# Four graph layers over one adjacency: embedding and output products with their side columns, and another order of first loads

## The chip, the cores and the metric

The kernel runs on one core of a Trainium2 chip. The metric is the device time of one execution in microseconds (us); before the change it is 1927.23 us, the median of three runs (1922.25 to 1927.78).

## The reference, cut to what matters

Node features `x` are 4096 x 128 and one adjacency `adj` is 4096 x 4096, all fp32. Four layers follow one another, each as `x = layernorm(x + layer(x, adj))`:

```
L0: msg = relu((adj @ x) @ W_msg.T + b_msg);  x1 = GRU cell(msg, x)
L1: h = exp0(log0(x) @ embed) (+) embed_bias;  neigh = exp0(adj @ log0(h))
    out = exp0(log0([x, neigh]) @ layer) (+) layer_bias
L2: alpha = softmax over adj != 0 of adj * s[None, :], s = x @ H_v;  out = alpha @ x
L3: three rounds v = mlp(adj @ u), u = mlp(adj @ v), of which five products are needed
```

`exp0`, `log0` and `(+)` are the hyperbolic maps: each scales a row by a function of its norm, so a row's factor can be put on behind a product. Of the L1 layer, `x @ embed`, `x @ layer[:128]` (the top part) and a few inner products of a row with fixed vectors (its sides) depend on a node alone; `neigh @ layer[128:]` (the bottom part) depends on the aggregation.

## The kernel before, in words

**Passes, blocks, chunks.** Every pass aggregates, for 8 blocks of 512 result nodes (`b`), over 8 chunks of 512 source nodes (`c`). A chunk is a 1 MB piece of the adjacency in one of eight places of `ring`. The passes are GRU (L0), HYPER (L1), ATTN (L2) and five MLP passes. TensorE multiplies chunks 0, 1 and 7 of GRU and HYPER as fp32 (eight passes of 512 columns each); of the other chunks ScalarE rounds a half into `adj_hi` (L936, `round_chunk`), VectorE subtracts it into `adj_lo` (`subtract_chunk`), and TensorE makes three products for each of four node tiles.

**Where a block's epilogue runs.** The order on each engine is written out by hand. TensorE runs the epilogue of block b in slots behind the chunks of block b + 1 (`slots`, L506): for GRU the message product behind chunk 0 (`gru_msg`), twelve passes of the gates behind chunk 1, the turn to node rows behind chunk 4, and behind chunk 7 `gru_embed`. The last GRU block takes slots 0 to 3 of the first HYPER block instead (`gru_tail`, L511).

**The embedding.** `gru_embed` (L448) makes, of each of four node tiles, a product of 128 columns with `embed` into one accumulator bank, one of 128 columns with the top part, and one of 4 columns with `side_w`. It first waits on `nodes_ready` of the block before, since VectorE's `lift_end` reads the embedding from the accumulator one block later.

**ScalarE in a GRU block** (L710): the copy `agg_pair` of the aggregation (L718), which `gru_msg` needs; a rounding; the tanh of the block before; gates; more roundings; `norms` (a root); two logarithms; then, behind the embedding, four squares with row sums, the copy of the sides, their root `y_root`, and four scaled copies of the top part.

**VectorE in a GRU block** (L1140 on): `lift_angle` of the block before (waits for its `y_root`), `adj_lo` of chunk 2, `lift_sum`, chunk 3, gates, chunks 4 and 5, the moments of the new rows, chunk 6, `gru_norm` (waits for ScalarE's `norms`), `norm_factors` (waits for the logarithms), `lift_end` of the block before, which writes `lifted`, the HYPER pass's operand.

**HYPER.** The first block reads `lifted` as it is, chunk by chunk, waiting on `nodes_ready` for each; chunk 7 is taken after two chunks of block 1 (`first_hyper`, L553). `hyper_out` (L463) makes, of the copy of a finished aggregation and its square, four sums of one column, four side products of two columns and four of 128 with the bottom part.

**First loads** (SP's queue, L347): 256 KB of nodes, chunk 0, the other 1.75 MB of nodes, chunk 1, all weights (1 MB), columns and rows, chunks 2 to 7, all of `xT` (2 MB). SP issues in order; a later chunk waits until its place in `ring` was used. Behind chunk 5 TensorE sums the weight columns (`centre_weights`), from which VectorE prepares the centred weights, the sides and then `x_lo`; block 1 of GRU waits for these.

## Time and profile before

| what | value |
|---|---|
| median of three runs (range) | 1927.23 us (1922.25 to 1927.78) |
| profiled execution | 1922.29 us, its span 1920.5 us |
| TensorE matmul busy (PE) | 1842.1 us, 96% |
| VectorE busy (DVE) | 1619.5 us, 84% |
| ScalarE busy (ACT) | 1349.7 us, 70% |
| transfers | 545.40 MB, mean 284 GB/s |
| mean granted clock of TensorE | 0.987 |

PE is TensorE's matmuls, PEld its weight loads. A row of a timeline gives the start, the time and the operation as output<-inputs with the count of merged instructions; behind it, in brackets, how long the engine was idle before and which instruction ended that. Starts of matmuls tell the pace, since they are pipelined. An fp32 product counts as two passes. L409, L1028, L1031 and L1034 are helpers that issue most instructions, so rows are told apart by their tiles: `acc` is an aggregation, `epi` any other product.

### The profile page before, as it was taken

To read this page: it belongs to the slowest core of one execution; us is meant where nothing else is said; L and a number is where in the kernel's file an instruction comes from. 1 tells how busy PE (TensorE), PEld (TensorE's weight loads), DVE (VectorE), ACT (ScalarE), POOL (GpSimd) and SP (SyncE) were. 2 spreads that over 40 slices of the span, in tenths; PEclk is the share of its full clock that TensorE was granted. 3 is DMA by queue.
4 is the path that set the end of the run, shared out by engine and by line. 5 is a ranking of instruction groups with operands and counts; after the bars stand their busy time and mean duration, and the time that the engine had idled before them with its cause. 6 is when DMAs were issued, how large, how long until landed. Compare 5 with 4: busy or idle time off the path is not lost.

```text
span 1920.5 us, 28499 instructions
## 1 busy us (share of the span) xinstructions
PE 1842.1 (96%) x9292; PEld 1454.9 (76%) x9292; DVE 1619.5 (84%) x2614; ACT 1349.7 (70%) x1632; POOL 0.8 (0%) x7
## 2 busy tenths in 40 slices
PE   7999999999959999999999999999999999999997
PEld 3565564667749999999788888888888888888885
DVE  1576675888889999998788888888889988889997
ACT  0564664877779988998677777777777777776774
POOL 0000000000000000000000000000000000000000
PEclk9999999999979999999999999999999999999998
DMA  9766665788825555555899999999999999999992
GB/s 395 290 239 242 218 233 205 288 303 311 299 87 198 189 186 189 182 188 185 291 343 341 341 347 346 341 341 343 341 343 341 341 344 341 342 347 349 353 354 103
DMA packets 75803, 545.40 MB, mean 284 GB/s; under 512 B 8544, under 2 KB 8544, under 8 KB 9824
## 3 DMA queue, kind: packets, MB, share of 16 engines
q1 hardware_dynamic: 75744, 544.58, 77.5%
q8 instruction: 41, 0.67, 0.1%
q14 instruction: 18, 0.15, 0.0%
HBM read 542.45 MB, written 2.10 MB: 284 GB/s over the span
## 4 chain that ended last, share of the span: by engine, by line
PE 70%; DVE 18%; issue 7%; ACT 2%; DMA 1%; DVEq 1%; SPq 0%; ACTq 0%
PE acc L409 59%; PE epi L409 11%; DVE ring L1028 6%; DVE adj_lo L1028 3%; DVE ring L1397 2%; DVE t L1034 1%; DVE work L1031 1%; DMA ring<-in_adj 1%; PE epi L621 1%; DVE sc L1028 1%; DVE stats L1048 0%; DVE x_gru L1031 0%; ACT t L741 0%; DVE t L1028 0%; DVE stats L1175 0%
## 5 line engine op out<-in xcount | busy, mean ns | idle before, releaser
L1028 DVE TENSOR_TENSOR adj_lo<-ring,adj_hi 128x1024 fp32r<-128x1024 f32 x780 | 902.5, 1218 | 137.4 <-ACT adj_hi L936 134.1
L936 ACT ACTIVATE adj_hi<-ring 128x1024 fp32r<-128x1024 f32 x780 | 771.8, 1050 | 106.2 <-PE acc L409 98.4
L409 PE MATMUL acc<-adj_hi,value_hi 128*128 128x512 f32 x1280 | 534.4, 418 | 4.4 <-DVE adj_lo L1028 4.4
L409 PE MATMUL acc<-adj_hi,value_lo 128*128 128x512 f32 x1280 | 501.1, 391 | 0.0
L409 PE MATMUL acc<-adj_lo,value_hi 128*128 128x512 f32 x1280 | 500.0, 391 | 0.0
L409 PEld LDWEIGHTS acc<-adj_hi,value_hi 128*128 128x128 f32 x1280 | 240.8, 188 | 71.3 <-DVE adj_lo L1028 15.5
L409 PEld LDWEIGHTS acc<-adj_lo,value_hi 128*128 128x128 f32 x1280 | 240.9, 188 | 66.4 <-issue 18.7
L409 PEld LDWEIGHTS acc<-adj_hi,value_lo 128*128 128x128 f32 x1280 | 240.6, 188 | 51.3
L871 ACT ACTIVATE ring<-ring,minus_max 128x2048 f32<-128x2048 f32 x64 | 128.3, 2005 | 29.8 <-DVE minus_max L1397 28.8
L1028 DVE TENSOR_TENSOR ring<-ring,xT 128x1536 f32<-128x1536 f32 (+2 forms) x65 | 146.5, 2254 | 2.2 <-ACT work L881 2.0
L409 PE MATMUL acc<-x_gru,pair 128*128 128x128 f32 x1024 | 126.4, 279 | 12.7 <-ACT pair L900 12.5
L1397 DVE CUSTOM_DVE_ANT_0 ring<-ring,work 128x4096 f32<-128x4096 f32 x31 | 137.2, 4425 | 1.1
L621 PE MATMUL epi<-ident,ring 128*128 128x128 f32 x1024 | 132.1, 275 | 4.9 <-ACT ring L871 4.9
L409 PEld LDWEIGHTS acc<-x_gru,pair 128*128 128x128 f32 x1024 | 120.3, 194 | 15.8 <-ACT pair L900 15.8
L409 PE MATMUL acc<-ring,x_in 128*128 128x512 f32 x232 | 110.3, 623 | 12.6 <-DMA ring<-in_adj 9.6
L621 PEld LDWEIGHTS epi<-ident,ring 128*128 128x128 f32 x1024 | 117.5, 143 | 5.2 <-ACT ring L871 5.2
L913 ACT ACTIVATE agg_pair<-acc 128x512 f32 (+1 forms) x40 | 23.8, 596 | 119.9 <-PE acc L409 119.9
L409 PE MATMUL acc<-ring,lifted 128*128 128x512 f32 x232 | 102.7, 593 | 0.0
L409 PEld LDWEIGHTS acc<-ring,x_in 128*128 128x128 f32 x232 | 45.3, 200 | 66.1 <-issue 61.9
L1034 DVE SCALAR_TENSOR_TENSOR t<-t 128x512 f32<-128x512 f32 x128 | 87.8, 686 | 7.4 <-ACT t L920 5.7
L920 ACT ACTIVATE t<-epi,cols 128x512 f32<-128x512 f32 x80 | 54.5, 681 | 41.3 <-PE epi L409 41.3
L409 PEld LDWEIGHTS acc<-ring,lifted 128*128 128x128 f32 x232 | 43.3, 190 | 48.4 <-issue 47.8
(187 smaller groups left out, 1978.5 us busy)
## 6 DMA issues: line engine op xcount, KB each, us to landing
ring<-in_adj SPq DMA_DIRECT2D x448, 1024.0 KB, 4.8
ring<-in_adj_rows SPq DMA_DIRECT2D x64, 1024.0 KB, 5.1
xT<-in_x_feats SPq DMA_DIRECT2D x1, 2048.0 KB, 25.9
out<-x_gru SPq DMA_DIRECT2D x8, 256.0 KB, 5.3
x_in<-in_x_nodes SPq DMA_DIRECT2D x1, 1792.0 KB, 9.0
w<-in_weights SPq DMA_DIRECT2D x1, 1024.0 KB, 13.0
brow<-in_rows SPq DMA_DIRECT2D x1, 320.0 KB, 13.3
x_in<-in_x_nodes SPq DMA_DIRECT2D x1, 256.0 KB, 3.1
```

The source lines that it names most:

```text
L409: return nc.tensor.matmul(o, lhsT, rhs, start=start, stop=stop)
L621: last = nc.tensor.transpose(bank_of[:, i % QT * P:(i % QT + 1) * P], row[:, j * P:(j + 1) * P], ident[:, :])
L871: nc.scalar.activation(half, half, ACT.Exp, bias=minus_max[:, k:k + 1], scale=-1.0, accum_out=half_sum[:, b % 2, h, k:k + 1])\
L913: nc.scalar.activation(aggT[:, :], acc[:, b % 2, :], ACT.Copy).then_inc(agg_copied, 1)
L920: nc.scalar.activation(t[2 + k][:, :], e[k][:, :], ACT.Identity, bias=cols[:, c:c + 1]).then_inc(hidden_lin, 1)
L936: nc.scalar.activation(adj_hi[hi_buffer(p, c, h)][:, :, :], ring[:, c, part, :], ACT.Copy).then_inc(hi_ready, 1)
L1028: return v.tensor_tensor(o, a, b, op)
L1031: return v.tensor_scalar(o, a, s1, s2, op0, *([op1] if op1 is not None else []))
L1034: return v.scalar_tensor_tensor(o, a, s, b, op0, op1, **how)
L1397: v.tensor_tensor_reduce(out=row, in0=row, in1=mask[k], scale=1.0, scalar=HIGHEST, op0=ALU.add, op1=ALU.min, accum_out=minus_max[:, k:k + ...
```

## The change

The sides get a place among the weights, behind `embed` and the top part, so that these 260 columns lie side by side, and two more columns ahead of the bottom part (130). `gru_embed` makes one product of 260 columns for each node tile, each into a bank of its own (banks 1 to 4), and moves from slot 7 to slot 5; its wait on `nodes_ready` goes. ScalarE copies the embedding's rows into `lifted`, and `lift_end` scales them there; `norms`, the root of the squares and the logarithms come behind the embedding; VectorE's `lift_angle` moves to the end of its own block. `hyper_out` makes one product of 130 columns for each tile. The nodes load chunk by chunk ahead of their adjacency chunk; the parameters come behind chunk 2 without the MLP weights, then the first 512 columns of `xT`, block 1's chunks 0 to 2, and the rest.

```diff
@@ -62,7 +62,11 @@
...
-SIDES = 4
+SIDES, OUT_SIDES = 4, 2
+
+PARAMS_AT, FEATS_AT = 2, 3
+
+OWN_WIDTH, OUT_WIDTH = 2 * P + SIDES, OUT_SIDES + P
...
 ACT_STAGES, DVE_STAGES = {1: 0, 3: 1, 5: 2, 7: 3}, {3: 0, 5: 1, 7: 2}
-(W_MSG, W_IH, W_HH, W_EMBED, W_TOP, W_BOT, W_UV, W_VU, W_ALL) = (0, 1, 4, 7, 8, 9, 10, 13, 16)
+(W_MSG, W_IH, W_HH, W_EMBED, W_TOP, W_SIDE, W_BOT, W_UV, W_VU,
+ W_ALL) = (0, 1, 4, 7, 8, 9, 10, 11, 14, 17)
 (C_MSG, C_IH, C_HH, C_UV, C_VU, C_HV, C_ALL) = (0, 1, 4, 7, 9, 11, 12)
@@ -207,6 +208,15 @@
         x_lo = over("x_lo", x_in_at, TILES, F)
         result = x_gru
         w = sb("w", W_ALL, P)
+        flat_w = w[:, :, :].rearrange("p k f -> p (k f)")
+
+        own_w = flat_w[:, W_EMBED * P:W_EMBED * P + OWN_WIDTH]
+        out_w = flat_w[:, W_BOT * P - OUT_SIDES:W_BOT * P + P]
+
+        def side_column(k):
+            at = W_SIDE * P + (k if k < SIDES else P - OUT_SIDES + k - SIDES)
+            return flat_w[:, at:at + 1]
+
         cols = sb("cols", C_ALL)
         bias_rz = sb("bias_rz", 2)
         brow = sb("brow", R_ALL, F)
@@ -265,15 +274,16 @@
         bank_pair = [epi[:, 2 * i:2 * i + 2, :].rearrange("p h w -> p (h w)")
                      for i in range(TURN_BANKS)]
-        def y_bank(b):
-
-            return e[1] if last_of_gru(b) else e[5]
+        own = epi[:, 1:1 + QT, 0:OWN_WIDTH]
+        near = epi[:, 0:QT, 0:OUT_WIDTH]
+        SCORE_BANK, SUM_BANK = e[4], e[5]
         adj_loaded = [sem(f"adj_loaded{c}") for c in range(CHUNKS)]
         adj_used = sem("adj_used")
         params_loaded = sem("params_loaded")
-        first_nodes_loaded, nodes_loaded = sem("first_nodes_loaded"), sem("nodes_loaded")
-        feats_loaded = sem("feats_loaded")
+        nodes_loaded = [sem(f"nodes_loaded{c}") for c in range(CHUNKS)]
+        first_feats_loaded, feats_loaded = sem("first_feats_loaded"), sem("feats_loaded")
+        last_weights_loaded = sem("last_weights_loaded")
         consts_ready = sem("consts_ready")
         bias_ready = sem("bias_ready")
         columns_summed = sem("columns_summed")
@@ -344,17 +354,23 @@
                              adj_rows[b, c // 2, :, c % 2, :]).then_inc(adj_loaded[c], 16)
-            sp.dma_start(x_in[:, 0:QT, :], x_nodes[:, 0:QT, :]).then_inc(first_nodes_loaded, 16)
             for c in range(CHUNKS):
+                tiles = slice(c * QT, (c + 1) * QT)
+                sp.dma_start(x_in[:, tiles, :], x_nodes[:, tiles, :]).then_inc(nodes_loaded[c], 16)
                 load(0, 0, c, first=True)
-                if c == 0:
-                    sp.dma_start(x_in[:, QT:, :], x_nodes[:, QT:, :]).then_inc(nodes_loaded, 16)
-                if c == 1:
-                    sp.dma_start(w[:, :, :], weights).then_inc(params_loaded, 16)
+                if c == PARAMS_AT:
+                    sp.dma_start(w[:, 0:W_UV, :], weights[:, 0:W_UV, :]).then_inc(params_loaded, 16)
                     sp.dma_start(cols[:, :], columns).then_inc(params_loaded, 16)
                     sp.dma_start(brow[:, :, :].rearrange("p r f -> p (r f)"),
                                  rows.to_broadcast([P, R_ALL * F])).then_inc(params_loaded, 16)
-            sp.dma_start(xT[:, :], x_feats).then_inc(feats_loaded, 16)
+            sp.dma_start(xT[:, 0:BW], x_feats[:, 0:BW]).then_inc(first_feats_loaded, 16)
+            for c in range(CHUNKS):
+                load(1, 1, c)
+                if c == FEATS_AT:
+                    sp.dma_start(xT[:, BW:], x_feats[:, BW:]).then_inc(feats_loaded, 16)
+                    sp.dma_start(w[:, W_UV:, :],
+                                 weights[:, W_UV:, :]).then_inc(last_weights_loaded, 16)
+
             def load_first_hyper():
                 base = HYPER * BLOCKS
@@ -448,36 +464,24 @@
             def gru_embed(b):
                 pe.wait_ge(dve_part, b + 1)
-
-                if not last_of_gru(b) and (not isinstance(b, int) or b > 0):
-                    pe.wait_ge(nodes_ready, b)
-                for k, o in ((W_EMBED, y_bank(b)), (W_TOP, e[2])):
-                    for q in range(QT):
-                        s = slice(q * P, (q + 1) * P)
-                        mm(o[:, s], t[3][:, s], weight(k))
-                for q in range(QT):
-                    last = mm(e[3][:, q * SIDES:(q + 1) * SIDES], t[3][:, q * P:(q + 1) * P],
-                              side_w[:, 0:SIDES])
+                for q in range(QT):
+                    last = mm(own[:, q, :], t[3][:, q * P:(q + 1) * P], own_w)
                 last.then_inc(mm_done, 1)
             def hyper_out(b):
                 pe.wait_ge(agg_copied, b + (BLOCKS + 1))
                 for q in range(QT):
-                    last = mm(e[3][:, q:q + 1], sqT[:, q * P:(q + 1) * P], ones[:, 0:1])
+                    last = mm(SUM_BANK[:, q:q + 1], sqT[:, q * P:(q + 1) * P], ones[:, 0:1])
                 last.then_inc(near_summed, 1)
                 for q in range(QT):
-                    at = QT + 2 * q
-                    mm(e[1][:, at:at + 2], aggT[:, q * P:(q + 1) * P], side_w[:, SIDES:])
-                for q in range(QT):
-                    s = slice(q * P, (q + 1) * P)
-                    last = mm(e[0][:, s], aggT[:, s], weight(W_BOT))
+                    last = mm(near[:, q, :], aggT[:, q * P:(q + 1) * P], out_w)
                 last.then_inc(mm_done, 1)
             def hyper_score(b):
                 pe.wait_ge(score_made, b + 1)
                 for q in range(QT):
-                    last = mm(e[2][:, q * P:(q + 1) * P],
+                    last = mm(SCORE_BANK[:, q * P:(q + 1) * P],
                               score[:, q:q + 1].to_broadcast([P, P]),
                               ident[:, :])
                 last.then_inc(score_turned, 1)
@@ -503,7 +507,7 @@
                 return {0: first, 2: second, 4: third}
-            slots = [{0: gru_msg, 1: gru_gates, 4: gru_turn, 7: gru_embed},
+            slots = [{0: gru_msg, 1: gru_gates, 4: gru_turn, 5: gru_embed},
                      {0: hyper_out}, {}]
             slots += [mlp_slots(r) for r in range(ROUNDS)]
@@ -546,8 +550,8 @@
                         if p:
                             pe.wait_ge(nodes_ready, (p - 1) * BLOCKS + c + 1)
-                        elif c < 2:
-                            pe.wait_ge((first_nodes_loaded, nodes_loaded)[c], 16)
+                        else:
+                            pe.wait_ge(nodes_loaded[c], 16)
                     aggregate_chunk(p, value, b, bank, c)
             def first_hyper():
@@ -671,13 +675,16 @@
                     pe.wait_ge(params_loaded, 48)
                     pe.wait_ge(consts_ready, 2)
-                    pe.wait_ge(feats_loaded, 16)
+                    pe.wait_ge(first_feats_loaded, 16)
                     pe.wait_ge(bias_ready, 1)
                     pe.wait_ge(x_hi_ready, len(split_chunks(GRU)))
                     pe.wait_ge(x_lo_ready, len(split_chunks(GRU)))
                 if p == GRU:
                     one(1, 1)
+
+                    pe.wait_ge(feats_loaded, 16)
+                    pe.wait_ge(last_weights_loaded, 16)
                 if p < ATTN:
                     one(2, 0)
                 with pe.Fori(1 if p < ATTN else 0, (BLOCKS - 2) // 2) as i:
@@ -734,22 +741,22 @@
                                      bias=cols[:, C_IH + 2:C_IH + 3]).then_inc(gate_new, 1)
                 round_at(5)
                 round_at(6)
-                norms(b)
-                log_pair(b)
                 act.wait_ge(mm_done, mm_before(GRU, b) + 4)
-                for q in range(QT):
-                    last = nc.scalar.activation(t[0][:, q * P:(q + 1) * P], y_bank(b)[:, q * P:(q + 1) * P],
+                nc.scalar.activation(lifted[:, bass.ds(b * QT, QT), :], own[:, :, 0:P], ACT.Copy)
+                for q in range(QT):
+                    last = nc.scalar.activation(t[0][:, q * P:(q + 1) * P], own[:, q, 0:P],
                                                 ACT.Square, accum_out=y_sq[:, q:q + 1])
                 last.then_inc(y_squared, 1)
                 sides = side[:, bass.ds(b, 1), :, :].rearrange("p b k q -> p (b k) q")
-                nc.scalar.activation(sides, e[3][:, 0:QT * SIDES].rearrange("p (q k) -> p k q", q=QT),
-                                     ACT.Copy)
+                nc.scalar.activation(sides, own[:, :, 2 * P:].rearrange("p q k -> p k q"), ACT.Copy)
+                norms(b)
                 act.wait_ge(y_squared, b + 1)
                 nc.scalar.activation(y_root[:, :], y_sq[:, :], ACT.Sqrt).then_inc(y_root_ready, 1)
+                log_pair(b)
                 act.wait_ge(ln_out, b + 1)
                 for q in range(QT):
                     last = nc.scalar.activation(top_part[:, bass.ds(b * QT + q, 1), :],
-                                                e[2][:, q * P:(q + 1) * P].unsqueeze(1), ACT.Copy,
+                                                own[:, q, P:2 * P].unsqueeze(1), ACT.Copy,
                                                 scale=row[5][:, q:q + 1])
                 last.then_inc(top_copied, 1)
@@ -947,8 +954,8 @@
                 return lambda c: mlp(r, b, ACT_STAGES[c]) if c in ACT_STAGES else None
-            act.wait_ge(nodes_loaded, 16)
             for m, c in enumerate(split_chunks(GRU)):
+                act.wait_ge(nodes_loaded[c], 16)
                 nc.scalar.activation(x_hi[:, m, :, :], x_in[:, c * QT:(c + 1) * QT, :],
                                      ACT.Copy).then_inc(x_hi_ready, 1)
             act.wait_ge(params_loaded, 48)
@@ -1141,8 +1148,6 @@
                 feats = xT[:, bass.ds(b * BW, BW)]
-                if lifting is not None:
-                    lift_angle(lifting)
                 subtract_at(b, 2, splitting)
                 if lifting is not None:
@@ -1166,6 +1171,7 @@
                 subtract_at(b, 6, splitting)
                 gru_norm(b)
                 norm_factors(b)
+                lift_angle(b)
                 if lifting is not None:
                     lift_end(lifting)
@@ -1232,7 +1238,7 @@
                 then(tt(alpha, wide[FACTOR][:, 0, :], A, ALU.mult))
                 then(tt(tiles(bias_part), per_feature(R_EMBED), per_row(beta), ALU.mult))
                 for q in range(QT):
-                    last = stt(at(lifted, b)[:, q, :], tiles(y_bank(b))[:, q, :], alpha[:, q:q + 1],
+                    last = stt(at(lifted, b)[:, q, :], at(lifted, b)[:, q, :], alpha[:, q:q + 1],
                                tiles(bias_part)[:, q, :], ALU.mult, ALU.add)
                 last.then_inc(nodes_ready, 1)
@@ -1242,7 +1248,7 @@
                 nm, beta, nb, Rs, Hs = row[17:22]
-                agg_sides = e[1][:, QT:3 * QT].rearrange("p (q k) -> p k q", k=2)
+                agg_sides = near[:, :, 0:OUT_SIDES].rearrange("p q k -> p k q")
                 own = side[:, bass.ds(b, 1), :, :].rearrange("p b k q -> p (b k) q")
                 dve.wait_ge(near_ready, b + 1)
@@ -1251,7 +1257,7 @@
                 dve.wait_ge(top_copied, b + 1)
                 dve.wait_ge(mm_done, mm_before(HYPER, b) + 1)
                 for q in range(QT):
-                    last = stt(tiles(t[0])[:, q, :], tiles(e[0])[:, q, :], beta[:, q:q + 1],
+                    last = stt(tiles(t[0])[:, q, :], near[:, q, OUT_SIDES:], beta[:, q:q + 1],
                                at(top_part, b)[:, q, :], ALU.mult, ALU.add)
                 last.then_inc(y_made, 1)
@@ -1522,13 +1528,13 @@
                 tt(at(x_lo, c), at(x_in, c), x_hi[:, m, :, :].bitcast(FP32),
                    ALU.subtract).then_inc(x_lo_ready, 1)
             gru(0)
+            dve.wait_ge(feats_loaded, 16)
             with dve.Fori(1, BLOCKS - 1) as b:
                 steps.restart()
                 gru(b, b - 1)
             steps.restart()
             gru(BLOCKS - 1, BLOCKS - 2, splitting=False)
             steps.restart()
-            lift_angle(BLOCKS - 1)
             lift_sum(BLOCKS - 1)
             v.tensor_copy(norm_in[:, 0:2, :], norm_out[:, 0:2, :]).then_inc(norms_asked, 1)
             dve.wait_ge(norms_ready, BLOCKS + 1)
@@ -1594,7 +1600,7 @@
     xs = a(x)
     weights = np.concatenate(
         [a(L0_gnn_W_msg).T, a(L0_gnn_W_ih).T, a(L0_gnn_W_hh).T, a(L1_gnn_embed),
-         a(L1_gnn_layer)[:F], a(L1_gnn_layer)[F:], a(L3_gnn_uv_W1), a(L3_gnn_uv_W2),
+         a(L1_gnn_layer)[:F], np.zeros((F, P), np.float32), a(L1_gnn_layer)[F:], a(L3_gnn_uv_W1), a(L3_gnn_uv_W2),
          a(L3_gnn_uv_W3), a(L3_gnn_vu_W1), a(L3_gnn_vu_W2), a(L3_gnn_vu_W3)], axis=1)
     columns = np.stack(
```

## Rows read from the trace of the kernel before

**Rows 1.** The chain of waits over the whole span: its shares by engine.
```profile
PE 70%; DVE 18%; issue 7%; ACT 2%; DMA 1%; DVEq 1%; SPq 0%; ACTq 0%
```
**Rows 2.** Waits of TensorE, 0 to 350 us: total us, times, longest.
```profile
PE epi L409 <- ACT agg_pair L718: 5.5, 7, 0.8
PE acc L409 <- DVE adj_lo L1028: 5.0, 7, 0.7
PE epi L409 <- DVE lifted L1034: 4.4, 6, 0.7
```
**Rows 3.** Timeline of TensorE, 157 to 196 us: start, us, operation, count [idle before].
```profile
159.25 3.60 PE L409 MATMUL acc<-ring,x_in 128*128 128x512 f32 x8
162.68 1.02 PE L409 MATMUL epi<-t,w 128*128 128x512 f32 x2
...
179.03 0.39 PE L409 MATMUL acc<-adj_hi,x_lo 128*128 128x512 f32 x1
180.16 0.50 PE L409 MATMUL acc<-adj_hi,x_hi 128*128 128x512 f32 x1 [0.74 <-DVE adj_lo L1028]
...
183.05 3.59 PE L409 MATMUL acc<-ring,x_in 128*128 128x512 f32 x8
187.34 2.02 PE L409 MATMUL epi<-w,t 128*128 128x128 f32 x16 [0.70 <-DVE lifted L1034]
...
190.01 3.68 PE L409 MATMUL acc<-ring,x_in 128*128 128x512 f32 x8
194.48 1.13 PE L409 MATMUL epi<-agg_pair,w 128*128 128x512 f32 x2 [0.78 <-ACT agg_pair L718]
```
**Rows 4.** Timeline of ScalarE, 157 to 196 us.
```profile
183.24 0.30 ACT L765 ACTIVATE logs<-clipped,ones 128x8 f32<-128x8 f32 x1 [2.71 <-DVE clipped L1031]
...
190.19 0.28 ACT L741 ACTIVATE t<-epi 128x128 f32<-128x128 f32 x1 [6.46 <-PE epi L409]
...
191.41 1.28 ACT L748 ACT_TABLE_LOAD   x1
...
193.81 0.61 ACT L718 ACTIVATE agg_pair<-acc 128x512 f32 x1
```
**Rows 5.** Timeline of VectorE, 157 to 196 us.
```profile
156.89 0.17 DVE L1028 TENSOR_TENSOR side<-side,sc 128x12 f32 x1 [5.89 <-ACT y_root L748]
...
181.15 0.17 DVE L1193 RECIPROCAL sc<-norm_out 128x4 f32<-128x4 f32 x1
```
**Rows 6.** Timeline of TensorE, 0 to 60 us.
```profile
6.52 6.48 PE L409 MATMUL acc<-ring,x_in 128*128 128x512 f32 x8 [6.52 <-DMA ring<-in_adj]
...
19.79 16.98 PE L409 MATMUL acc<-ring,x_in 128*128 128x512 f32 x32 [2.81 <-DMA ring<-in_adj]
36.61 0.59 PE L409 MATMUL epi<-w,ones 128*128 128x256 f32 x2
...
47.30 3.67 PE L409 MATMUL acc<-ring,x_in 128*128 128x512 f32 x8 [3.00 <-DVE x_lo L1028]
```
**Rows 7.** Stretches: length, busy us (count) by engine, PEclk, DMA share, GB/s.
```profile
18.00:20.00 2.00, 0.21 (x1) 0.21 (x2) 0.00 (x0) 0.00 (x0) 0.00 (x0) 0.75 0.99 418
...
44.00:46.00 2.00, 0.30 (x1) 0.00 (x0) 2.00 (x4) 0.60 (x1) 0.00 (x0) 1.00 1.04 434
```
**Rows 8.** Timeline of TensorE, 296 to 372 us.
```profile
321.93 1.95 PE L409 MATMUL epi<-w,t 128*128 128x128 f32 x16
...
324.53 20.85 PE L409 MATMUL acc<-ring,lifted 128*128 128x512 f32 x48
```
**Rows 9.** Timeline of TensorE, 363 to 420 us.
```profile
370.13 1.05 PE L409 MATMUL epi<-ones,agg_pair 128*128 128x1 f32 x8 [1.50 <-ACT agg_pair L780]
...
398.89 1.03 PE L409 MATMUL epi<-side_w,agg_pair 128*128 128x2 f32 x8
399.78 1.14 PE L409 MATMUL epi<-w,agg_pair 128*128 128x128 f32 x8
```
**Rows 10.** Costliest groups of the page: count, busy us, mean ns, idle before.
```profile
L936 ACT ACTIVATE adj_hi<-ring 128x1024 fp32r<-128x1024 f32 x780 | 771.8, 1050 | 106.2 <-PE acc L409 98.4
```

More of the change, by code:

```diff
@@ L149, in first_hyper_used @@
     return CHUNKS + c + (0 if c < HYPER_AHEAD else 1)
-def last_of_gru(b):
-    return isinstance(b, int) and b == BLOCKS - 1
 def in_pass(b):
@@ L216, in build @@
         score = sb("score", QT)
-        side_w = sb("side_w", SIDES + 2)
         side = sb("side", BLOCKS, SIDES, QT)
@@ L372, in _ @@
                     load_first_hyper()
-                with sp.Fori({GRU: 1, HYPER: 2}.get(p, 0), BLOCKS) as b:
+                with sp.Fori({GRU: 2, HYPER: 2}.get(p, 0), BLOCKS) as b:
                     for c in range(CHUNKS):
@@ L790, in hyper_near @@
                 act.wait_ge(near_summed, b + 1)
-                nc.scalar.activation(near_norm[:, :], e[3][:, 0:QT],
+                nc.scalar.activation(near_norm[:, :], SUM_BANK[:, 0:QT],
                                      ACT.Sqrt).then_inc(near_rooted, 1)
@@ L827, in hyper_row @@
                 act.wait_ge(score_turned, b + 1)
-                nc.scalar.activation(score_row[:, bass.ds(b * BW, BW)], e[2][:, :],
+                nc.scalar.activation(score_row[:, bass.ds(b * BW, BW)], SCORE_BANK[:, :],
                                      ACT.Identity, scale=-1.0).then_inc(score_ready, 1)
@@ L1502, in _ @@
                      -1.0 / F, w[:, W_EMBED:W_TOP + 1, :], ALU.mult, ALU.add))
-            stt(side_w[:, 2:3], e[5][:, 2 * P:2 * P + 1], -1.0 / F, cols[:, C_HV:C_HV + 1],
+            stt(side_column(2), e[5][:, 2 * P:2 * P + 1], -1.0 / F, cols[:, C_HV:C_HV + 1],
                 ALU.mult, ALU.add)
@@ L1506, in _ @@
                                    4: (W_BOT, R_LAYER), 5: (W_BOT, R_HV)}.items():
-                dot(side_w[:, k:k + 1], w[:, weight, :], brow[:, r, :])
+                dot(side_column(k), w[:, weight, :], brow[:, r, :])
             dot(score_sums[:, 1:2], brow[:, R_LAYER, :], brow[:, R_HV, :])
@@ L1515, in _ @@
             dve.wait_ge(bias_ready, 1)
-            dve.wait_ge(feats_loaded, 16)
+            dve.wait_ge(first_feats_loaded, 16)
             steps.restart()
```

## The prediction

> **What bounds the kernel now.** I read the chain of waits first. Its shares [rows 1] say that TensorE holds 70% of the path to the end, VectorE 18%, transfers 1%. So time comes out only where TensorE works or stands still, and the next question is where it stands still while the changed code runs, the GRU pass (0 to about 325 us) and the HYPER pass after it. The waits of TensorE up to 350 us [rows 2] name three stalls that come back in every GRU block: for `agg_pair` (the copy of a finished aggregation, 7 times), for `adj_lo` (7 times), for `lifted` (6 times). The timeline of TensorE over one block [rows 3] shows where each sits: before chunk 6 (`adj_lo`), after chunk 7 and before the embedding (`lifted`), after chunk 0 of the next block and before the message product (`agg_pair`). The same timeline gives the normal price of an fp32 chunk, 162.68 - 159.25 = 3.43 us for eight passes of 512 columns, or 0.84 ns a column. ScalarE and VectorE over that block [rows 4, 5] show why the last stall exists: the embedding ends at 190.0, ScalarE then squares, copies, loads a table, takes a root and scales, and only behind all that copies the aggregation at 193.81. VectorE itself stood idle for 5.89 us waiting for that root. The start is read in a timeline of its own [rows 6] and in its clock [rows 7].
>
> **The embedding as one product, at slot 5 (eight blocks).** Before, a node tile has three fp32 products of 128, 128 and 4 columns; the 24 passes take 190.01 - 187.34 = 2.67 us [rows 3], 2.60 where nothing waits (324.53 - 321.93, [rows 8]). After, it has two passes of 260 columns: 8 x 260 x 0.84 ns = 1.75 us. No row shows 260 columns; 0.84 ns a column comes from 512 and is the nearest. From above, a pass could cost as much as one of 512 (8 x 0.43 = 3.43 us). I take 1.75: 0.9 saved a block.
>
> At slot 5 the product stands between chunk 5 and chunk 6. Its own wait (`dve_part`) was already passed by the turn at slot 4. The stall for `adj_lo` is 180.16 - 179.03 less one step of 0.23, that is 0.90; VectorE makes that `adj_lo` on its own schedule, so 1.75 us of embedding covers it: 0.90 saved. The wait on `nodes_ready` goes because ScalarE now copies the rows from the accumulator into `lifted`, and VectorE scales them there; the stall it made is 187.34 - 183.05 - 3.43 = 0.86. The third, 194.48 - 190.01 - 3.43 = 1.04, goes if ScalarE is free when chunk 7 ends or within 3.43 us of it.
>
> What is queued behind the moved wait: on ScalarE, `norms(b)` now stands behind the embedding, the row copy, the four squares and the sides. Counted from the end of the embedding: 0.2 to start, the added copy 0.6 (as the copy at 193.81), squares and sides 191.41 - 190.19 = 1.2, a table load 1.28, the root: VectorE gets its norms 3.35 us later. Then clip to logarithm 183.24 - 181.15 = 2.1, two logarithms 0.5, four scaled copies as four squares (1.1), and the aggregation copy (0.6) can end at about 7.7 us [rows 4, 5]. TensorE needs it after chunks 6, 7 and 0: 12 passes of 0.23, then 3.43 twice, 9.6 us. Margin 1.9 us. VectorE waits for the norms with nothing before it (its idle time moves there from the root), then runs 187.34 - 181.15 = 6.2 us to the end of `lift_end`, with the moved `lift_angle` (five steps of 0.17, [rows 5]) in between: done at 10.4. Its next work, `adj_lo` of the next block's chunk 2, needs ScalarE's rounding, which cannot be ready before the message (two passes, 0.9) and a rounding of 1.05 [rows 10] behind those 9.6: 11.5. Margin 1.1, and `adj_lo` has more slack behind it (the fourth rival). One of ScalarE's four table loads a block goes too, since both roots now share one. So nothing new is late, and a full period loses 0.94 + 0.90 + 0.86 + 1.04 = 3.7 us. There are six: 22.4. The first block has no `lifted` wait before its embedding and saves 0.9 + 0.9 = 1.8; its `agg_pair` stall is in the six.
>
> **The last GRU block.** Its embedding runs at slot 3, inside the first HYPER block. It saves 0.85 there and 1.04 at its message. But `lift_end` of block 6, which chunk 6 of HYPER waits for, is now queued on VectorE behind block 7's norms, so behind ScalarE's copies: by the chain above 10.4 us after the embedding, where TensorE arrives after two chunks, 6.9 us. New stall 3.5 us. Block 7's own `lift_end` comes some 7.5 us after that, and TensorE has three chunks (10.3 us) before it is needed: no second stall. Net -1.6 us. Bounds: none of that stall (VectorE faster than the sum) to 7 us (TensorE's clock falls in it, below).
>
> **The output product with its sides.** In a HYPER block the eight passes of 2 columns go, 399.78 - 398.89 = 0.89 us [rows 9]; 130 columns instead of 128 cost 8 x 2 x 0.84 ns, nothing. TensorE has no wait in a steady block there, so six blocks save 5.3 us. Block 0's product stood behind a 1.50 us wait at 370.13 for the next copy, which transfers and rounding set; its saving is likely eaten there. Block 7's has no next block behind it, and no row shows what waits for it: 0 to 0.9. Both count 0 (1.8 together at most).
>
> **First loads.** TensorE starts at 6.52 on the same two transfers as before; its first eight passes take 6.48 [rows 6]. The 1.75 MB of remaining nodes no longer stand ahead of chunk 1, nor 1 MB of weights ahead of chunk 2; the wait for chunk 2 ends at 19.79 now, and in it the clock fell towards 1.2 GHz (0.75 of full speed in the slice 18 to 20, [rows 7]). At the 418 to 434 GB/s of those slices a chunk with its nodes (1.31 MB) lands every 3.1 us, the parameters (1.05 MB) cost 2.5 once, behind chunk 2: chunk 3 lands near 18.4, TensorE is there at 6.52 + 6.48 + 2 x 3.43 = 19.9. So it runs on without a gap: column sums after six chunks at 30.2 instead of 36.61. From there VectorE's preparation sets block 1's start, 47.30 - 36.61 = 10.7 us later: 40.9, with TensorE waiting 3.3 us as it now waits 3.00. The first 512 columns of `xT` land by 32, before VectorE needs them. Gain 6.4; I take 6.0 for the eight more issues. Block 1's loads follow at once, its chunk 3 by about 48, needed at 57. The waits for the rest of `xT` and the last weights are passed by then.
> Seven node loads of 256 KB replace one of 1.75 MB. "DMA: Bandwidth & Descriptors" of the Trainium skill (section Bandwidth) advises batches of at least 1 MiB and gives 78% of peak there, 32% at 64 KB, for transfers issued alone. If the queue ran so at each small load, by an estimate from that page at half rate (0.6 us each), chunk 5 would land 1 us late and the gain be 5.0.
>
> **Sum**: 6.0 + 1.8 + 22.4 - 1.6 + 5.3 = 33.9 us. The profiled execution took 1922.29 us (span 1920.5): 1888.4. The median of three runs is 4.9 above it, the lowest agrees with it; I forecast 1889.
>
> **Rivals.**
> First: the new queue on ScalarE is late. The margin of 1.9 us is small against a chain of several handovers between two engines. If it slips 4.1 us, 2.2 more than that, an `agg_pair` stall of 2.2 takes the place of today's: six periods keep 1.5 instead of 3.7, so 1889 + 13 = 1902. For it: ScalarE's copies read accumulator banks in four pieces, which no row shows. Against: it loses a table load.
> Second: the clock. The wait of 2.81 us before 19.79 came with a fall, and the 32 passes behind it took 16.98 us, 3.3 more than four chunks at 3.43; the wait of 3.00 before 47.30 came with none (1.00 in 44 to 46, [rows 7]). Two waits of 3.3 and 3.5 us stand in the new kernel. At 3.3 us each, both make it 1896.
> Third: the wide product saves nothing, at 3.43 us a block: 8 x 1.7 = 13.4 more, 1902. Against: eight passes of 4 columns and sixteen of 128 now take 2.6 us, so a pass has a floor near 0.11 us, and one of 260 columns lies far above it.
> Fourth, slower: VectorE's chain `norms`, logarithm, `lift_angle`, `lift_end` becomes the loop's length, because `adj_lo` for the next block stands behind it. Place: before chunk 2 of every block. TensorE gets there 9.6 us, a message, a chunk and the twelve gate passes (0.9 + 3.4 + 5.2) after the embedding, 19.1; the chain with a first `adj_lo` ends at 10.4 + 1.2. It decides from 7.5 us of slip. At 14 us (each of its four changes of engine 3.5 us dearer) seven blocks lose 6.5 each, 45: 1934. No row shows such a price.
>
> **How the numbers follow.** Forecast 0.72, 1882 to 1897 alone; late ScalarE 0.11; clock 0.09; dear product 0.04; slower 0.02; the rest is smaller losses of several kinds. The range 1880 to 1902 takes in the rivals that stay faster. A measurement of this kernel can tell 0.3% (6 us) from no change: faster 0.96, same 0.02, slower 0.02.
>
> **What would show it.** Passes of 260 columns 0.22 us apart; none of the three stalls in a GRU block and a period of about 32.5 us; VectorE's long wait on `norm_out` rather than `y_root`; a stall of about 3.5 us before a chunk on `lifted`, behind the last embedding; block 1 starting near 41; HYPER blocks of 26.9. It is wrong if an `agg_pair` stall remains, if chunk 1 or 2 still waits for transfers, or if the six periods shorten by less than 2 us each.

## The result, and the profile after

The changed kernel takes 1893.92 us (median of four runs, 1889.09 to 1894.74) against 1925.28 us of the kernel before (four runs, 1922.25 to 1927.78): a ratio of 0.9839, 95% interval 0.982 to 0.9857. The forecast was 1889. The profiled execution took 1893.99 us with a span of 1892.2, which is 28.3 less than 1920.5; the steps of the forecast added up to 33.9.

First the chain of waits of the changed kernel, its shares by engine: TensorE holds 77% instead of 70 [rows 1], so even more of the time is TensorE's.

```profile
PE 77%; DVE 14%; issue 5%; ACT 2%; DMA 1%; DVEq 0%; SPq 0%; ACTq 0%
```

The waits of TensorE in the changed kernel, 0 to 350 us (in total, times, longest):

```profile
PE acc L425 <- DMA ring<-in_adj: 8.1, 2, 6.6
PE acc L425 <- DVE lifted L1041: 3.3, 1, 3.3
PE acc L425 <- DVE x_lo L1035: 3.0, 1, 3.0
PE epi L425 <- ACT agg_pair L787: 2.2, 1, 2.2
PE epi L449 <- DVE t L1035: 1.8, 1, 1.8
```

The three stalls that came back in every GRU block [rows 2] are gone; what is left comes once each. Over one block, the timeline of TensorE (131 to 180 us) shows the new order: the embedding behind chunk 5; chunk 6 of the block; its chunk 7 and chunk 0 of the next block, both fp32, as 16 passes without a gap; the message; chunk 1; the gates.

```profile
132.64 1.91 PE L425 MATMUL epi<-w,t 128*128 128x260 f32 x8
...
137.16 7.03 PE L425 MATMUL acc<-ring,x_in 128*128 128x512 f32 x16
144.02 1.02 PE L425 MATMUL epi<-agg_pair,w 128*128 128x512 f32 x2
144.88 3.60 PE L425 MATMUL acc<-ring,x_in 128*128 128x512 f32 x8
...
176.30 1.02 PE L425 MATMUL epi<-agg_pair,w 128*128 128x512 f32 x2
```

From message to message it is 176.30 - 144.02 = 32.28 us, where it was 194.48 - 158.28 = 36.20. The row at 194.48 is in [rows 3]; the message one block earlier stands in the same timeline of the kernel before:

```profile
158.28 1.12 PE L409 MATMUL epi<-agg_pair,w 128*128 128x512 f32 x2 [0.79 <-ACT agg_pair L718]
```

ScalarE and VectorE in the same block of the changed kernel:

```profile
136.40 1.28 ACT L766 ACT_TABLE_LOAD   x1
...
141.43 0.61 ACT L725 ACTIVATE agg_pair<-acc 128x512 f32 x1
```
```profile
143.89 1.16 DVE L1041 SCALAR_TENSOR_TENSOR lifted<-lifted,sc,work 128x128 f32 x4 [0.17 <-DVE work L1035]
146.75 2.36 DVE L1035 TENSOR_TENSOR adj_lo<-ring,adj_hi 128x1024 fp32r<-128x1024 f32 x2 [1.71 <-ACT adj_hi L943]
...
170.22 0.18 DVE L1199 RECIPROCAL sc<-norm_out 128x4 f32<-128x4 f32 x1 [3.35 <-ACT norm_out L766]
```

The copy ends at 142.04 and TensorE needs it at 144.02: the margin is 2.0 us. VectorE's long wait is now the one for `norm_out`, 3.35 instead of 5.89 for the root [rows 5]. `lift_end` ends at 145.05, and VectorE then still waits 1.71 for ScalarE, so it does not set the loop.

The start, the last embedding's surroundings and the first HYPER blocks on TensorE's timeline (chunks there are 8 passes):

```profile
6.64 12.94 PE L425 MATMUL acc<-ring,x_in 128*128 128x512 f32 x24 [6.64 <-DMA ring<-in_adj]
21.01 10.54 PE L425 MATMUL acc<-ring,x_in 128*128 128x512 f32 x24 [1.42 <-DMA ring<-in_adj]
31.38 0.59 PE L425 MATMUL epi<-w,ones 128*128 128x256 f32 x2
...
42.06 5.37 PE L425 MATMUL acc<-ring,x_in 128*128 128x512 f32 x8 [2.99 <-DVE x_lo L1035]
47.27 1.02 PE L425 MATMUL epi<-agg_pair,w 128*128 128x512 f32 x2
...
291.84 1.92 PE L425 MATMUL epi<-w,t 128*128 128x260 f32 x8
293.60 7.03 PE L425 MATMUL acc<-ring,lifted 128*128 128x512 f32 x16
303.88 15.70 PE L425 MATMUL acc<-ring,lifted 128*128 128x512 f32 x32 [3.25 <-DVE lifted L1041]
...
344.21 1.05 PE L425 MATMUL epi<-ones,agg_pair 128*128 128x1 f32 x8 [2.23 <-ACT agg_pair L787]
...
346.18 5.21 PE L425 MATMUL acc<-ring,lifted 128*128 128x512 f32 x8
```

Behind each of the three waits the passes are slow: 5.37 instead of 3.67 for a chunk [rows 6], 15.70 instead of 13.72 for four (4 x 3.43), 5.21 instead of 3.60. Stretches of the same kernel show why (length, then busy time of each engine, granted clock, share and speed of transfers): the clock stands near 0.5, which is the lower of its two levels, 1.2 GHz (0.76 where only a part of the stretch is slow).

```profile
42.00:44.00 2.00, 1.94 (x3) 0.94 (x4) 0.00 (x0) 0.00 (x0) 0.00 (x0) 0.55 1.00 425
...
304.00:306.00 2.00, 2.00 (x4) 0.89 (x5) 1.83 (x16) 0.00 (x0) 0.00 (x0) 0.76 0.35 143
346.00:348.00 2.00, 2.00 (x6) 0.97 (x5) 2.00 (x3) 1.97 (x3) 0.00 (x0) 0.50 0.40 160
```

How far the changed kernel is ahead at the same point of TensorE's work, and what each stretch gave:

| point | before | after | ahead | stretch | forecast |
|---|---|---|---|---|---|
| block 1 begins | 47.30 | 42.06 | 5.24 | +5.24 | +6.0 |
| its message | 50.80 | 47.27 | 3.53 | -1.71 (clock) | 0 |
| next message | 85.87 | 79.50 | 6.37 | +2.84 | +1.8 |
| last message, six periods on | 303.08 | 273.09 | 29.99 | +23.62 | +22.4 |
| behind the last embedding | 324.53 | 293.60 | 30.93 | +0.94 | +1.9 |
| first HYPER product | 347.99 | 322.19 | 25.80 | -3.25 stall, -1.98 clock, +0.10 | -3.5 |
| last HYPER product | 534.39 | 505.74 | 28.65 | +4.45, -1.6 (clock) | +5.3 |
| end of the span | 1920.5 | 1892.2 | 28.3 | -0.35 | 0 |

(The forecast's 1.9 in the fifth line contains 1.04 for a message wait that this table has in the lines above it.)

### The profile page after: what moved, and what is told of

It is laid out like the page before. It is cut to its first block, busy times and chain, and to the rows that moved or that the text cites. A ratio compares the mean times of both kernels' runs of the same rounds, so it can differ in the third digit from the quotient of the medians.

```text
span 1892.2 us, 28111 instructions
## 1 busy us (share of the span) xinstructions
PE 1825.3 (96%) x9100; PEld 1441.1 (76%) x9100; DVE 1620.9 (86%) x2614; ACT 1342.8 (71%) x1632; POOL 0.8 (0%) x7
## 4 chain that ended last, share of the span: by engine, by line
PE 77%; DVE 14%; issue 5%; ACT 2%; DMA 1%; DVEq 0%; SPq 0%; ACTq 0%
PE acc L425 66%; PE epi L425 10%; DVE ring L1035 6%; DVE ring L1403 2%; DVE work L1038 1%; DVE t L1041 1%; DMA ring<-in_adj 1%; PE epi L625 1%; ACT adj_hi L943 0%; DVE stats L1055 0%; DVE adj_lo L1035 0%; DVE sc L1035 0%; DVE lifted L1038 0%; DVE t L1035 0%; DMA ring<-in_adj_rows 0%
## 5 line engine op out<-in xcount | busy, mean ns | idle before, releaser
L425 PE MATMUL acc<-x_gru,pair 128*128 128x128 f32 x1024 | 126.0, 278 | 12.5 <-ACT pair L907 12.3
```

The source lines that it names most:

```text
L425: return nc.tensor.matmul(o, lhsT, rhs, start=start, stop=stop)
```

## The experiments

Four undo or vary a part of the change, three take away one of the waits that are left, and the last puts four of them together. Ratios are against runs of the kernel before on the same chip.

**The embedding back at slot 7**, all else as changed:

```diff
-            slots = [{0: gru_msg, 1: gru_gates, 4: gru_turn, 5: gru_embed},
+            slots = [{0: gru_msg, 1: gru_gates, 4: gru_turn, 7: gru_embed},
```

> The changed kernel with one edit: the embedding back at slot 7, behind chunk 7. My theory: the place carries the gain, since everything that ScalarE has to do between the embedding and the next aggregation copy (7.6 us in the changed kernel's trace) then fits only behind one chunk, 3.43 us. So a stall for agg_pair of about 4.2 us comes back in each of seven GRU blocks and the 0.9 us stall for adj_lo before chunk 6 with it: period 37.4 us instead of 32.27, span about 1892 + 36 = 1928, no faster than the kernel before. Rival: the product in one piece and the rows kept aside carry the gain, the place is worth only the 0.9 us cover: period 33.2, span about 1898.

Measured: 1948.29 us (1945.33 to 1949.13), ratio 1.0105 (1.0067 to 1.0142), 1% slower than the kernel before. Its waits of TensorE, 0 to 350 us, and its timeline at one message:

```profile
PE epi L425 <- ACT agg_pair L725: 28.6, 7, 4.1
...
PE acc L425 <- DVE adj_lo L1035: 5.1, 7, 0.8
```
```profile
166.25 2.07 PE L425 MATMUL epi<-agg_pair,w 128*128 128x512 f32 x2 [4.10 <-ACT agg_pair L725]
168.11 4.11 PE L425 MATMUL acc<-ring,x_in 128*128 128x512 f32 x8
```

The messages of the seven blocks run from 85.50 to 324.82: six periods of 39.04 to 40.56 us, 39.9 on average, where the theory had 37.4. The wait for the copy is 4.0 to 4.1 us, seven times, and the old `adj_lo` stall is back. ScalarE's longer queue behind the embedding is what makes the 4.1: at slot 5 TensorE has chunks 6, 7 and 0 between embedding and message, which hide it, and at slot 7 only chunk 0. So, with ScalarE's new order, the place of the product carries the gain of the periods, and the rival (the width carries it) fell. No run has ScalarE's old order with the new product, so what the place is worth without that longer queue stays open. The kernel is 20 us slower than the theory's time, and the rows say why: behind each wait the message takes 2.07 instead of 1.02 and the chunk is slow too, so that from message to gates it is 172.06 - 166.25 = 5.81 us here and 133.00 - 125.69 = 7.31 one block earlier, where the changed kernel has 4.30. Over the seven blocks that is 1.5 to 3.0 us each, 16.5 together.

**The products apart again** (three for the embedding, two for the output), at slot 5:

```diff
-                for q in range(QT):
-                    last = mm(own[:, q, :], t[3][:, q * P:(q + 1) * P], own_w)
+                for at, width in ((0, P), (P, P), (2 * P, SIDES)):
+                    for q in range(QT):
+                        last = mm(own[:, q, at:at + width], t[3][:, q * P:(q + 1) * P],
+                                  own_w[:, at:at + width])
...
-                    last = mm(near[:, q, :], aggT[:, q * P:(q + 1) * P], out_w)
+                    mm(near[:, q, 0:OUT_SIDES], aggT[:, q * P:(q + 1) * P], out_w[:, 0:OUT_SIDES])
+                for q in range(QT):
+                    last = mm(near[:, q, OUT_SIDES:], aggT[:, q * P:(q + 1) * P],
+                              out_w[:, OUT_SIDES:])
```

> The changed kernel with one edit: the embedding and the output product again as separate products (128, 128 and 4 columns; 2 and 128 columns), in the same banks and slots. My theory: TensorE is the bound in both passes, so each block pays its passes: 0.87 us in eight GRU blocks (the 1.75 us of the wide product against 2.6) and 0.89 in six HYPER blocks, 12 us in all, span about 1904. Rival: the waits behind it (ScalarE's copies in GRU, transfers in HYPER) take most of it, and the difference stays under 4 us.

Measured: 1906.49 us (1905.49 to 1912.83), ratio 0.9908 (0.9875 to 0.994); its span of 1904.7 is 12.5 over that of the changed kernel. The period is 33.2 us (messages at 112.69, 145.88 and 179.07), 0.9 more than with one product. No new wait stands in the GRU blocks. So the two wide products are worth about 12.5 us of the 28, and in GRU all of that is TensorE's own passes.

**The old order of loads**, with the rest of the change:

```diff
...
-                tiles = slice(c * QT, (c + 1) * QT)
-                sp.dma_start(x_in[:, tiles, :], x_nodes[:, tiles, :]).then_inc(nodes_loaded[c], 16)
                 load(0, 0, c, first=True)
-                if c == PARAMS_AT:
...
+                if c == 0:
+                    sp.dma_start(x_in[:, QT:, :], x_nodes[:, QT:, :]).then_inc(nodes_loaded, 16)
+                if c == 1:
...
-                load(1, 1, c)
...
```

> The changed kernel with the first loads in the order of the kernel before. My theory: block 1 starts at 47.3 instead of 42.06, and with the clock as in the kernel before (no fall behind that wait) its message product at 50.8 instead of 47.27, so 3.5 us more, span about 1896. Rival: the earlier loads are worth the whole 5.2 us between the starts (then the clock fall behind the wait for x_lo has nothing to do with the wait and comes in this kernel too: message at 52.7, span 1897.6); or nothing, if the transfers of block 1 set the pace later.

Measured: 1895.43 us (1893.85 to 1897.64), ratio 0.9836 (0.9799 to 0.9873): 1.5 us more than the changed kernel, where the theory had 3.5. TensorE's timeline of this run:

```profile
7.87 6.29 PE L418 MATMUL acc<-ring,x_in 128*128 128x512 f32 x8 [7.87 <-DMA ring<-in_adj]
14.66 3.67 PE L418 MATMUL acc<-ring,x_in 128*128 128x512 f32 x8 [0.51 <-DMA ring<-in_adj]
21.17 14.00 PE L418 MATMUL acc<-ring,x_in 128*128 128x512 f32 x32 [2.83 <-DMA ring<-in_adj]
```

The 32 passes behind the wait of 2.83 take 14.00 us; in the kernel before, behind 2.81, they took 16.98 [rows 6]. The old order's 3 us of slow clock, which the forecast had counted as gain of the new order, came in one execution and not in the other. Without falls on either side the new order is worth (49.20 - 7.87) - (45.67 - 6.96) = 2.6 us from first matmul to block 1's message (45.67 and 6.96 are of the run below that ends block 6 early, which has the new loads and no fall here).

**Block 6 ended early**: in the last GRU block ScalarE's norms and logarithms come ahead of the embedding's copies, and VectorE's `lift_end(6)` ahead of `lift_angle(7)` (`splitting` is false in that block alone):

```diff
                 round_at(6)
+                if not splitting:
+                    norms(b)
+                    log_pair(b)
...
-                lift_angle(b)
+                if splitting:
+                    lift_angle(b)
                 if lifting is not None:
                     lift_end(lifting)
+                if not splitting:
+                    lift_angle(b)
```

> The changed kernel, in the last GRU block alone: ScalarE makes norms and logarithms ahead of the embedding's copies, and VectorE runs lift_end of block 6 ahead of lift_angle of block 7. My theory: the 3.25 us wait of TensorE on lifted before chunk 6 of HYPER goes, and with it the fall of the clock behind it (32 passes in 15.70 us instead of 13.72): 5.2 us less there, span about 1887. Rival: what follows is bound by transfers or by ScalarE's rounding, and the wait comes back as a longer one for agg_pair at the second output product (2.23 us now): under 2 us less.

Measured: 1887.70 us (1886.93 to 1888.84), ratio 0.9794 (0.9758 to 0.983). TensorE's timeline, from behind the last embedding:

```profile
292.02 20.76 PE L425 MATMUL acc<-ring,lifted 128*128 128x512 f32 x48
315.39 0.95 PE L425 MATMUL epi<-ones,agg_pair 128*128 128x1 f32 x8
...
337.67 1.87 PE L425 MATMUL epi<-ones,agg_pair 128*128 128x1 f32 x8 [2.50 <-ACT agg_pair L792]
```

Six chunks run through. From the embedding to the first HYPER product it takes 315.39 - 290.27 = 25.12 us instead of 322.19 - 291.84 = 30.35: 5.23 saved, 3.25 of the wait and 1.98 of the clock behind it. So the wait on `lifted` is the queue position that the forecast named. 1.8 come back at the next product, where the wait for the copy is 2.50 and the clock is low already in the products (1.87 instead of 1.05), which leaves 3.4 for the edit. Another 1.6 of this run's gain is not the edit's: the clock did not fall behind its `x_lo` wait, and block 1's message stands at 45.67.

**`x_lo` early**: VectorE makes `x_lo` of four of the five chunks before the column sums instead of behind the weights:

```diff
+            x_low(split_chunks(GRU)[:4])
             dve.wait_ge(columns_summed, 1)
...
-            for m, c in enumerate(split_chunks(GRU)):
...
+            x_low(split_chunks(GRU)[4:])
             gru(0)
```

> The changed kernel with VectorE making x_lo of chunks 2 to 5 ahead of its preparation of the centred weights, while it waits for the column sums, and only chunk 6 behind it. My theory: TensorE's wait of 2.99 us for x_lo is VectorE's 22 small operations and then five subtractions in a row; without four of these (2.5 us) it is 0.5 us or less, and too short for a fall of the clock behind it. The message product of block 1 comes 2.5 us sooner than in a run without a fall, 4.4 us sooner than in the changed kernel's profile (47.27): between 42.8 and 43.3, span about 1887.8 where the other stretches are alike. Rival: the transfers of block 1 or the wait for the parameters take the place of it, under 1 us.

Measured: 1891.01 us (1890.34 to 1891.28), ratio 0.9815 (0.979 to 0.9839).

```profile
39.25 3.67 PE L425 MATMUL acc<-ring,x_in 128*128 128x512 f32 x8 [0.65 <-DVE x_lo L1035]
42.76 1.02 PE L425 MATMUL epi<-agg_pair,w 128*128 128x512 f32 x2
```

On this timeline the message stands at 42.76, 4.5 us sooner than in the changed kernel: 2.34 of wait, 1.70 of clock, 0.46 of a start that was earlier anyway. Of that 2.9 us reach the median (3.6 at the end of the profiled execution): here the 32 passes behind the wait on `lifted` take 16.84 instead of 15.70.

**Copies first**: in a HYPER block ScalarE copies the finished aggregation (`hyper_copy`) ahead of `hyper_var`, the root of a variance of the block before that, with its table load.

```diff
-                if c == 5 and in_pass(b - 2):
-                    hyper_var(b - 2)
                 if c == 5 and in_pass(b - 1):
                     hyper_copy(b - 1)
+                if c == 5 and in_pass(b - 2):
+                    hyper_var(b - 2)
+                if c == 5 and in_pass(b - 1):
                     hyper_near(b - 1)
```

> The changed kernel with ScalarE making the copies of a HYPER aggregation ahead of the root of the variance (a table load of 1.28 and 0.2 us) instead of behind it. My theory: the wait of 2.23 us before the second output product (1.50 before the change) is ScalarE's queue: its rounding ends at 341.7, the copies wait behind the table load. They come 1.5 us sooner, the wait falls to about 0.7 us, no fall of the clock follows it (chunk 0 behind it in 3.6 instead of 5.21 us): 3 us less, span about 1889. Rival: the rounding itself is late because of its transfers, and with the variance later VectorE's layer sums are late too: no gain, or a new wait for adj_lo.

Measured: 1886.51 us (1885.05 to 1891.74), ratio 0.9799 (0.9772 to 0.9826). TensorE's timeline at the second HYPER product:

```profile
341.11 1.05 PE L425 MATMUL epi<-ones,agg_pair 128*128 128x1 f32 x8 [1.00 <-ACT agg_pair L787]
...
343.00 3.60 PE L425 MATMUL acc<-ring,lifted 128*128 128x512 f32 x8
```

The wait shrinks from 2.23 to 1.00 and the chunk behind it runs at full clock, 3.60 instead of 5.21: 1.2 and 1.6 us. The next four blocks gain another 1.2 (the products at 367.92 and 474.80, 106.88 us apart, in the changed kernel 372.92 and 481.04, 108.12). Some 1.9 of this run's gain is not the edit's: the clock did not fall behind its `x_lo` wait of 3.00 us, and the message stands at 45.39. The 2.3 us that it gains behind 475 us are the clock's too. In the first block of ATTN TensorE waits for ScalarE in both kernels, first the changed one, then this run:

```profile
539.89 3.21 PE L425 MATMUL acc<-x_gru,pair 128*128 128x128 f32 x16 [2.66 <-ACT pair L907]
```
```profile
533.83 2.05 PE L425 MATMUL acc<-x_gru,pair 128*128 128x128 f32 x16 [2.51 <-ACT pair L908]
```

Behind the wait the changed kernel's clock is at 0.64 and 0.51 from 540 to 544 us, and these 16 passes and the 8 behind them take 1.6 us longer than here. In the last block's epilogue a product of two passes takes 2.08 there and 1.13 here, behind the same wait of 1.50. Whether the edit had a part in that stays open.

**Parameters behind chunk 4** instead of chunk 2 (one execution):

```diff
-PARAMS_AT, FEATS_AT = 2, 3
+PARAMS_AT, FEATS_AT = 4, 3
```

> The changed kernel with the parameters (704 KB of weights, the columns, the broadcast rows) behind chunk 4 instead of chunk 2. Theory: TensorE's wait of 1.42 us before chunk 3 is the parameters alone, whose small pieces take longer than their bytes: the wait goes, column sums 1.4 us sooner (29.9 instead of 31.38), start of block 1 at 40.7. Rival: the seven small node loads are what is slow, each costs time of the queue, and chunk 3 or a later one is waited for all the same, by about 1 us.

Measured: 1893.48 us, span 1891.7. TensorE's timeline, and the starts of ScalarE's rounding of the nodes of chunks 2, 3 and 4, each of which waits for its transfer:

```profile
6.75 23.39 PE L425 MATMUL acc<-ring,x_in 128*128 128x512 f32 x48 [6.75 <-DMA ring<-in_adj]
29.97 0.59 PE L425 MATMUL epi<-w,ones 128*128 128x256 f32 x2
...
40.65 5.37 PE L425 MATMUL acc<-ring,x_in 128*128 128x512 f32 x8 [3.00 <-DVE x_lo L1035]
```
```profile
11.25 0.63 ACT L959 ACTIVATE x_hi<-x_in 128x512 fp32r<-128x512 f32 x1 [9.22 <-DMA x_in<-in_x_nodes]
14.38 0.63 ACT L959 ACTIVATE x_hi<-x_in 128x512 fp32r<-128x512 f32 x1 [2.50 <-DMA x_in<-in_x_nodes]
17.54 0.63 ACT L959 ACTIVATE x_hi<-x_in 128x512 fp32r<-128x512 f32 x1 [2.53 <-DMA x_in<-in_x_nodes]
```

Chunk 3's wait is gone, and a chunk with its nodes (1.31 MB) lands every 3.13 to 3.16 us, 0.415 MB a us, as the forecast's 3.1. So the small node loads are not slow, and that rival fell. What cost more than estimated are the parameters: in the changed kernel the same roundings of chunks 2 and 3 start at 11.20 and 18.30, 7.10 apart, which leaves 3.95 for them where the forecast had 2.5. (Behind chunk 4 they cost 3.16 by the same count, 23.85 - 17.54 - 3.15.) The message came hardly sooner for it, at 45.86, because the clock fell behind the `x_lo` wait.

**Four edits together**: block 6 ended early, `x_lo` early, copies first, parameters behind chunk 4.

> All four edits together: norms ahead of the embedding's copies in the last GRU block, x_lo of four chunks early, HYPER's copies ahead of the variance's root, parameters behind chunk 4. If each takes away its own wait: 5.2 + 4.4 + 3 + 1.4 = 14 us under the changed kernel's profile, span about 1878. If the waits only move to the next place (ScalarE in HYPER's first blocks above all), some 8 us, 1884.

Measured: 1878.19 us (five runs, 1877.01 to 1879.48), ratio 0.9746 (0.9725 to 0.9767), 15.7 us under the changed kernel. Its waits of TensorE, 0 to 420 us, and the first 360 us as one stretch:

```profile
PE acc L425 <- DMA ring<-in_adj: 7.9, 1, 7.9
PE epi L449 <- DVE t L1041: 1.8, 1, 1.8
PE epi L425 <- ACT agg_pair L792: 0.9, 1, 0.9
PE acc L425 <- DVE x_lo L1041: 0.6, 1, 0.6
```
```profile
0.00:360.00 360.00, 348.70 (x1150) 210.98 (x1150) 248.88 (x802) 216.57 (x379) 0.85 (x7) 1.00 0.78 295
```

No wait over 1.8 us is left behind the first transfer, and the granted clock of these 360 us is 1.00.

## Why the prediction was right, and where it was not

**The GRU blocks** held. The four products of 260 columns cost 293.60 - 291.84 = 1.76 us (forecast 1.75), all three stalls went, and a period lost 3.94 us for the forecast's 3.7. ScalarE's copy ended 7.6 us behind the embedding, against 7.7 in the working, with a margin of 2.0 for 1.9; VectorE's `lift_end` 10.65 for 10.4. The rivals of the late ScalarE and of VectorE's chain fell here, and the run at slot 7 shows what the first would have cost without the two chunks. The rival of the dear product fell with the 1.76.

**The last block's new stall** held: 3.25 us for 3.5, in the place named, and the run that ends block 6 early shows its cause to be the order on ScalarE and VectorE.

**HYPER** gave 4.45 for 5.3. Block 0's saving was eaten as forecast: the product there waits 2.23 us for its copy, where it waited 1.50 [rows 9]. The forecast put that wait down to transfers and rounding; with the copies first 1.2 of it goes, so that much was ScalarE's order. In steady blocks "TensorE has no wait" held no longer: from the third to the seventh product it is 481.04 - 372.92 = 108.12 us where it was 508.81 - 397.97 = 110.84, which saves 0.68 a block and not 0.89, with a wait of 0.47 for the copy among them, at 427.24. With the copies first the four blocks take 106.88, 0.99 a block less than before.

**The first loads** were mis-sized: 5.24 us to block 1's start for 6.0. The step that failed is the landing of chunk 3, at 21.0 and not 18.4, for which TensorE waited 1.42: the parameters cost 3.95 us of transfers, not 2.5, which is 1.45 of the 2.6. Another 0.8 had gone by when the nodes of chunk 2 were there (11.20, where 6.64 + 3.15 + 0.63 makes 10.4); its cause was not followed. The gain itself was read from an execution in which the old order's wait had pulled the clock down; the run with the old loads shows 2.6 without that. The estimate by the Trainium skill ("DMA: Bandwidth & Descriptors", section Bandwidth: batches of at least 1 MiB, measured on transfers issued from GpSimd) was for loads of 256 KB that run at less than full speed. These loads are issued by SP and stand between loads of 1 MB, and the landings 3.15 us apart disagree with it.

**The clock** is the step that missed, and with it the forecast time. The sum charged nothing for it, since it was set apart as a rival with two waits at 3.3 us each (1896). Three waits met it, at 1.71, 1.98 and 1.6 us, 5.3 together, and 33.9 less the measured 28.3 is 5.6. So the measured 1893.9 lies between forecast and rival, nearer to the rival: its mechanism came, at about half its price, and also behind the HYPER copy, whose wait the forecast had left at nothing. The other differences about cancel: the GRU blocks gave 1.3 us more than forecast (2.84 + 23.62 + 0.94 for 1.8 + 22.4 + 1.9), the first loads 0.8 and HYPER 0.9 less. One of the four executions took 1889.09 us, the forecast's time, at a mean granted clock of 0.988; the other three, at 0.986, took 1893.85 to 1894.74. [Rows 6] and [rows 7] already showed one fall behind 2.81 us and none behind 3.00; weighing that as one in two, for two waits at 3.3, would have put 3.3 us into the sum.

## What to carry to other kernels

When a step is moved, list what is queued behind it on each engine it feeds and how much work of the bounding engine lies between it and its first reader: here three chunks hid 7.6 us of ScalarE, and with one between them the same code was slower than before. A wait of a few us on TensorE is to be priced with the slow passes that may follow it; taking one away gave up to 1.6 times its length on the spot here (5.23 for 3.25), of which 1.8 came back at the next wait. A gain read from one execution should be separated from what the clock did in that execution.

## What the runs showed of the hardware

The same wait is followed by half clock in one execution and not in another. Over the runs of this study and the two kernels (each number the passes behind one wait):

| wait of TensorE | passes behind it | at full clock | fell |
|---|---|---|---|
| 2.81, 2.83 us, chunk 2 of the old loads | 32 | 14.00 (once) | 16.98 (once) |
| 3.0 us, `x_lo` | 8 | 3.67 (four kernels) | 5.20 to 5.37 (four) |
| 3.96 to 4.11 us, message with the embedding at slot 7 | 2 | never | 2.07 or 2.08 instead of 1.02 (seven) |
| 3.15 to 3.26 us, `lifted` | 32 | never | 15.70 to 16.84 (seven) |
| 1.83 to 2.53 us, HYPER's copy | 8 | never | 4.72 to 5.21 (seven) |
| 2.51 to 2.66 us, first block of ATTN | 16 | 2.05 (once, behind 2.51) | 2.63 to 3.68 (nine) |
| 0.78 to 2.16 us, chunk 3 of the new loads | 24 | 10.54 (six) | never |
| 0.95 to 1.50 us, HYPER's copy | 8 | 3.60 (three) | never |

The length of a wait alone does not decide it: 2.16 us at the start stayed free and 1.83 before HYPER's product did not. The Trainium skill ("TensorE: Matmul & The Clock Gate", section "Part 1: The HAM clock gate (the 'warmup' mystery)") says that the chip's view of the engine's activity runs free of the kernel, and that the same kernel meets it differently from run to run; the second line of the table agrees: eight kernels with the same passes behind the same wait, one execution of each, came out four and four. The executions of the kernel before beside these runs go from 1921.20 us at a mean granted clock of 0.988 to 1934.27 at 0.982. What separates the two kinds of wait beyond that was not tried.
